# Statistics of the memory's last retrieved rows: BN_STATS on VectorE in place of ScalarE's accumulating passes

**Trace summary.** The page is one execution under the profiler, slowest core; times in us unless marked ns, Lnnn a source line. Parts: engine busy times, 40 slices in busy tenths (PEclk is TensorE's granted clock), DMA queues, the critical chain, the costliest instruction groups (busy, mean ns, idle before and its releaser), DMA issues.

```text
span 629.1 us, 11811 instructions
## 1 busy us (share of the span) xinstructions
PE 604.0 (96%) x3280; PEld 516.2 (82%) x3281; DVE 541.5 (86%) x1008; ACT 475.2 (76%) x1053; POOL 530.0 (84%) x616
## 2 busy tenths in 40 slices
PE   6999999999997899999999999999879999999997
PEld 4878998989876688888888888887658989899896
DVE  6999999998878999999999999999969878788673
ACT  5767676777565798988898988988777777767662
POOL 1779888897847899999999999999927998988863
PEclk9999999999998899999999999999999999999999
DMA  7740000000000000000000000000001122110221
GB/s 240 235 161 2 1 2 0 0 0 2 2 0 1 1 2 0 1 2 0 0 0 0 0 0 0 0 0 2 1 2 34 34 68 68 34 67 33 68 68 67
DMA packets 19283, 18.79 MB, mean 30 GB/s; under 512 B 1328, under 2 KB 19248, under 8 KB 19248
## 3 DMA queue, kind: packets, MB, share of 16 engines
q1 hardware_dynamic: 19248, 18.36, 8.9%
HBM read 9.97 MB, written 8.39 MB: 29 GB/s over the span
## 4 chain that ended last, share of the span: by engine, by line
POOL 28%; PE 26%; issue 13%; ACT 1%; DVE 1%; POOLq 0%
PE bank L1307 13%; PE bank L1355 8%; POOL kact L287 7%; POOL bhalf L280 7%; POOL rhalf L298 6%; POOL ret L305 6%; PE bank L1328 2%; POOL bhalf L278 1%; PE bank L1485 1%; POOL rhalf L296 1%; PE bank L1374 1%; POOL xk_lo L312 0%; ACT xn L825 0%; PE bank L1475 0%; POOLq L35 0%
## 5 line engine op out<-in xcount | busy, mean ns | idle before, releaser
L1440 PE MATMUL bank<-wkv_centred,m_xnT 128*128 128x256 f32 x512 | 123.5, 385 | 3.7 <-DVE khat L649 3.7
L1355 PE MATMUL bank<-wffn,kact 128*128 128x256 f32 x512 | 116.5, 380 | 0.7 <-DVE wkv_centred L403 0.6
L1440 PEld LDWEIGHTS bank<-wkv_centred,m_xnT 128*128 128x128 f32 x512 | 98.6, 194 | 18.8 <-issue 4.7
L1355 PEld LDWEIGHTS bank<-wffn,kact 128*128 128x128 f32 x512 | 95.0, 190 | 13.4 <-DVE wkv_centred L403 1.0
L312 POOL TENSOR_TENSOR xk_lo<-xk,xk_hi 128x1024 fp32r<-128x1024 f32 x30 | 71.1, 2369 | 39.6 <-ACT xk_hi L841 39.6
L1162 POOL TENSOR_TENSOR res<-res,gating_buffers 128x1024 f32 (+1 forms) x31 | 74.7, 2410 | 13.3 <-DVE gating_buffers L453 13.0
L655 DVE TENSOR_TENSOR xn<-bank,khat 128x1024 f32<-128x1024 f32 x64 | 77.9, 1219 | 1.3
L655 DVE TENSOR_TENSOR gating_buffers<-bank,khat 128x1024 f32<-128x1024 f32 x64 | 77.8, 1217 | 0.0
L1155 POOL TENSOR_TENSOR xr_lo<-xr,xr_hi 128x1024 fp32r<-128x1024 f32 x30 | 71.2, 2374 | 1.3
L1485 PE MATMUL bank<-wo_centred,normedT 128*128 128x256 f32 x256 | 65.6, 385 | 2.4 <-ACT normedT L998 1.3
L1307 PE MATMUL bank<-wffn_hi,xr_hi 128*128 128x256 f32 x240 | 67.5, 281 | 0.0
(11 more groups left out here) (143 smaller groups left out, 1580.3 us busy)
## 6 DMA issues: line engine op xcount, KB each, us to landing
res<-x SPq DMA_DIRECT2D x15, 512.0 KB, 4.3
out<-res SPq DMA_DIRECT2D x15, 512.0 KB, 2.9
res<-x SPq DMA_DIRECT2D x2, 256.0 KB, 2.9
out<-res SPq DMA_DIRECT2D x2, 256.0 KB, 2.1
wffn<-w_k SPq DMA_DIRECT2D x1, 256.0 KB, 4.7
wffn<-w_r SPq DMA_DIRECT2D x1, 256.0 KB, 5.7
wo<-w_o SPq DMA_DIRECT2D x1, 256.0 KB, 5.9
wffn<-w_v SPq DMA_DIRECT2D x1, 256.0 KB, 6.2
```

Of the source, the lines that this page charges most:

```text
L1355: last = nc.tensor.matmul(dst[:, i, :], x[:, f, i * P:(i + 1) * P], wffn[:, w, f, :], start=f == 0, stop=f == FC - 1)
L1440: last = nc.tensor.matmul(dst[:, i, :], m_xnT[:, f, i * P:(i + 1) * P], wkv_centred[:, f, col:col + D], start=i == 0 and f == 0, stop=f == ...
```

**Starting point.**

| | us |
|---|---|
| median of 3 runs | 634.93 (631.97 to 635.07) |
| profiled execution | 631.17 |
| its span, first to last instruction | 629.1 |
| TensorE busy (matmuls) | 604.0 (96%) |
| VectorE busy | 541.5 (86%) |
| GpSimd busy | 530.0 (84%) |
| ScalarE busy | 475.2 (76%) |

**Computes.**

```python
x = x + 0.5 * ffn(layernorm(x))
x = x + attn(layernorm(x))          # attn itself returns its input + ...
x = x + 0.5 * ffn(layernorm(x))

# ffn: mixes each row with the row before, then
out = sigmoid(xr @ W_r) * (square(relu(xk @ W_k)) @ W_v)

# attn (the "memory"): keys and values as quaternions
keys = keys / max(norm(keys), 1e-12)
memory = cumsum(quat_mul(values, keys), axis=1)
retrieved = quat_mul(memory, quat_conj(keys)) / sqrt(position)
normed = (retrieved - mean) / sqrt(var + 1e-5) * ln_g + ln_b
return x + (normed @ Wo.T + bo)
```

**Change tried.** For the last step of sequence 1 alone, VectorE computes mean and variance of the two retrieved tiles with BN_STATS and BN_AGGR into two new small tiles. It does so behind the feed-forward's first receptance mix and ahead of the feed-forward's statistics `stats_of(0, 1)`. ScalarE's two accumulating passes over each tile go, and its root reads the variance in place of the sum of squares. All other steps keep the passes.

```diff
+        last_st = sb("last_st", [P, 2, STAT])
+        last_mv = sb("last_mv", [P, 2, 2])
...
+                def last_moments():
+                    for i in range(2):
+                        dve.wait_ge(ret_done[i], MS)
+                        nc.vector.bn_stats(last_st[:, i, :], ret[:, 1, i, :]).then_inc(m["last_st_done"], 1)
+                    dve.wait_ge(m["last_st_done"], 2)
+                    for i in range(2):
+                        last = nc.vector.bn_aggr(last_mv[:, i, :], last_st[:, i, :])
+                    last.then_inc(m["last_mv_done"], 1)
...
             first_mix_receptance()
+            last_moments()
             stats_of(0, 1, last_scales)
...
+                def last_std():
+                    act.wait_ge(m["last_mv_done"], 1)
+                    for i in range(2):
+                        last = nc.scalar.activation(n_std[:, 1, i:i + 1], last_mv[:, i, 1:2], ACT.Sqrt,
+                                                    bias=eps_pos[:, NT - 2 + i:NT - 1 + i])
                     last.then_inc(m["std_done"], 1)
...
             first_relus()
-            ret_means(NP - 1, 1)
-            ret_squares(NP - 1, 1)
-            std(NP - 1, 1)
+            last_std()
             ret_normalize(NP - 1, 1)
```

More of the change, by code:

```diff
@@ L245, in macaron @@
         ffn_sems = [{n: sem(f"f{i}_{n}") for n in FFN_SEMS} for i in range(2)]
-        MEM_SEMS = ["x_st_done", "x_mv_done", "x_moments_done", "x_var_done", "x_power_done", "x_std_done", "x_rstd_done", "x_shift_done", "x_scales_done", "x_gain_done", "mean_done", "squares_done", "std_done", "rstd_done", "xn_done", "T_done", "xnT_done",
+        MEM_SEMS = ["x_st_done", "x_mv_done", "x_moments_done", "x_var_done", "x_power_done", "x_std_done", "x_rstd_done", "x_shift_done", "x_scales_done", "x_gain_done", "mean_done", "squares_done", "last_st_done", "last_mv_done", "std_done", "rstd_done", "xn_done", "T_done", "xnT_done",
                     "res_done", "K_done", "V_done", "ksq_done", "ksum_done", "above_done", "knorm_done",
@@ L735, in steps @@
                     rounds(dve, NP, 2, 2, lambda j, has: body(j, has, next_stats, next_scales, next_keys), 4)
+                def last_moments():
[6 more added lines that the diff above has]
+                    last.then_inc(m["last_mv_done"], 1)
                 def last_scales():
                     ln_inverse(NP - 1, 1)
-                return x_variance, x_scales, x_gains, first_inverse, first_bind, steps, store_x, last_scales
+                return x_variance, x_scales, x_gains, first_inverse, first_bind, steps, store_x, last_moments, last_scales
             first_stats, stats_of, memory_stats, ffn_steps, last_gating, _, begin = ffn(0)
-            x_variance, x_scales, x_gains, first_inverse, first_bind, mem_steps, store_x, last_scales = mem()
+            x_variance, x_scales, x_gains, first_inverse, first_bind, mem_steps, store_x, last_moments, last_scales = mem()
             scales_by_root, first_difference, first_mix_key, first_mix_receptance = begin
@@ L945, in std @@
                     last.then_inc(m["std_done"], 1)
+                def last_std():
[3 more added lines that the diff above has]
+                                                    bias=eps_pos[:, NT - 2 + i:NT - 1 + i])
+                    last.then_inc(m["std_done"], 1)
                 def normalize(j, b):
@@ L1055, in steps @@
                     rounds(act, NP, 2, 2, lambda j, has: body(j, has, next_root, next_normalize, next_evict), 1)
-                return first_normalize, evict_xT, first_keys, steps, ret_means, ret_squares, std, ret_normalize, evict_nT
+                return first_normalize, evict_xT, first_keys, steps, last_std, ret_normalize, evict_nT
             act.wait_ge(consts_pool, POOL_CONSTS)
@@ L1061, in _ @@
             normalize, keep_moments, evict_xT, key_high, receptance_high, ffn_steps, root, normalize_by_tile, _ = ffn(0)
-            first_normalize, memory_evict_xT, first_keys, mem_steps, ret_means, ret_squares, std, ret_normalize, evict_nT = mem()
+            first_normalize, memory_evict_xT, first_keys, mem_steps, last_std, ret_normalize, evict_nT = mem()
             root(0)
```

**Outcome.** Run time went down by 0.68%.

The changed kernel took 629.3 us (median of 6 runs, 628.29 to 631.11) against 634.28 us for the kernel before beside it (6 runs, 631.97 to 635.07): a ratio of 0.9932, with a 95% interval of 0.9909 to 0.9955. By the ratio that is 4.3 us less (2.9 to 5.8), about twice what was forecast; the two medians lie 5.0 us apart.

A forecast was written before the change was run, and what follows sets the result against it. The kernel was taken as bound, where the change acts, by one serial handoff between the memory and the second feed-forward. The reciprocal coming 1.9 us earlier gave 634.9 - 1.9 = 633.0 us, range 630.9 to 634.7.

The forecast's parts named there:

- The chain: At the memory's handover to the second feed-forward: the reciprocal starts near 461.27, not 463.19, 1.9 us earlier.
- That what is gained at the handover reaches the end: Behind the handover: output product, second normalization and feed-forward's fill move forward together; TensorE is busy throughout 478 to 553 us.
- it should end earlier by the same amount: TensorE's end, behind the second feed-forward's fill: earlier by the handover's 1.9 us, 634.9 - 1.9 = 633.0 us, 0.3% faster.
- the base of the sum: Whole kernel before the change: 634.9 us, from which the forecast subtracted 1.9 us.
- The rival named: VectorE's new BN_STATS stall until 459.10, making reciprocal and feed-forward's fill late: about 636 us; no chance of its own given.

The follow-up runs named there:

- A longer version of the same: The changed kernel with ScalarE's passes kept ahead of the root, unused, and its squares made twice: 634.69 us median of 12 runs, ratio 1.0028.

**Why the prediction was right about the path and wrong about the size.**

**The main cause.** At the handover from the memory to the second feed-forward TensorE waits for the last normalized rows. The change cut this wait from 2.34 to 0.27 us, and that paid twice: the chain became 2.0 us shorter, and the granted clock no longer fell behind the wait. Two comparisons separate the parts. With the kernel before left as it was, and four matmuls on zeros, which nothing reads, put into TensorE's wait, the chain kept its length and the kernel still gained 1.75 us on the mean (631.84 against 633.59 us, ratio 0.9971, with an interval of 0.9957 to 0.9985). The first traces with the change and without it differ by 2.0 us of span, both at full clock there. Together that is 3.75 of the 4.1 us by which the means differed in a larger comparison (629.74 us of 7 executions against 633.84 of 30), though the intervals are wide: 1.0 to 2.7 us for the 1.75, and 2.6 to 6.1 for the 4.1. A second pair of traces, in which the clock fell in the unchanged kernel, shows both parts in one place: from the relus' start to GpSimd's first subtraction of the feed-forward it is 12.61 us with the change and 16.36 without, again 3.75.

**The chain: right.** The prediction had VectorE's moments ready at 459.7 to 459.8, a microsecond before ScalarE was free, and the reciprocal at 461.27; the trace after has 459.89 and 461.18. The two BN_STATS were sized at 0.35 us, the spacing of four in a row, and took 0.42 and 0.43. The forecast of 1.9 us on the path came out as 2.0 us of span.

**That what is gained at the handover reaches the end: right.** TensorE is busy for all of 478 to 553 us before and after, and nothing in the second feed-forward gave the gain back.

**The step that failed: "it should end earlier by the same amount".** The amount was the 1.9 us by which the reciprocal comes earlier, and the sum had no other term. So the prediction priced the wait by its length alone, from one trace in which TensorE's clock stayed at 2.4 GHz behind it. A second trace of the unchanged kernel, with the same wait of 2.34 us, has a granted clock of 0.60 and 0.55 in the four microseconds that follow, mostly 1.2 GHz. There the output product took 3.66 instead of 2.21 us, and the way from the last transposes to GpSimd's first subtraction was 1.69 us longer. The gain with TensorE kept at work, 1.75 us on the mean, is about as large, and its interval of 1.0 to 2.7 us has most executions pay this; how many is not shown. The Trainium skill, "TensorE: Matmul & The Clock Gate", section "Part 1: The HAM clock gate (the "warmup" mystery)", says that the gate follows how busy TensorE has been, and that its watching runs free of the kernel's start, so that one kernel comes out differently from run to run. The two traces of the unchanged kernel agree: 1.00 in one and 0.91 in the other over 455 to 475 us. A smaller part of the miss is the base of the sum: 634.9 us was the median of three executions, and six measured 634.28.

**What could have been seen.** The profiled execution of before took 631.17 us, and the three timed ones 631.97 to 635.07. The prediction took its durations from the quick execution and subtracted them from the median of the slower ones without asking what the slower ones held beside. That was a hint and no more: the second traced execution, with the fall behind the wait, took 631.90 us at a mean clock of 0.994, against 0.993 without the fall. Only the clock of the stretch behind the wait shows it.

**The rival named did not come.** Statistics stalled in VectorE's order were to make the reciprocal late and the time 636 us. The second BN_STATS stalled for 0.38 us, hidden behind the relus.

**What stays open.** Outside the span an execution of the kernel before spends 2.07 us and one of the changed kernel 1.74, on the mean. These 0.3 us are the rest of the 4.1, and no run tells where they come from. With ScalarE's passes kept and their results unused the kernel was still 0.22% faster (interval 0.02% to 0.42%), of which its chain, 0.14 us shorter, explains only a part; the rest goes with a mean clock of 0.992 against 0.990, and no run tells in which stretch. A longer version of the same, with TensorE waiting 3.32 us, was 0.28% slower.

**What to carry to other kernels.**

A wait of TensorE is priced with what the granted clock does behind it, and one trace need not show that: take more than one, and read the clock of the stretch behind the wait, not the mean of the execution. Where TensorE waits at the joint of two stages, a few matmuls on zeros that end before the awaited data arrive tell the two costs apart, and here they were worth 0.29% by themselves; too many of them delay the real work (0.95 us with eight). Moving the statistics to an engine that was idle at the joint gained both here.

**What the runs showed of the hardware that was not expected.**

- A wait of 2.19 to 3.32 us between two full stretches of TensorE's work was followed by the lower clock in three traces, and a wait of 2.34 us in a fourth was not. The fall came late: the transposes right behind the wait still ran at 1.00 (0.66 us for four), and it was the output product after them, behind a further 0.67 or 0.68 us of waiting, that met it.
- A fall cost 1.5 to 1.7 us: from the last transposes to GpSimd's first subtraction it was 11.43 to 11.65 us in the three traces with it, and 9.92 to 9.97 in the five without.
- With waits of 0.27 us (the changed kernel, two traces) or 0.61 us (four matmuls on zeros put into it), and with none (eight), the stretch ran at 1.00 throughout.
- The clock differs between executions elsewhere too: over 186 to 222 us, where the memory begins, it was 0.91 in the first trace of either kernel and 0.95 in the second, and over 12 to 16 us 1.00 in the first trace of either kernel and 0.57 in the second trace of the changed one. As either kernel has it, that is scatter which the change doesn't touch. The second trace of the changed kernel comes to the handover's relus 0.95 us later than the first (460.64 against 459.69), and its span is 0.9 us longer. Single executions of one program differ by up to 5.7 us (631.34 to 637.07 in 30 runs of the kernel before); how much of that comes from which stretch is not shown.
